# Scatters of the sorted batches in steps of two from the start of the hinge, row loads ahead of the output weights, and post and router steps at other places

## The chip, the cores and the metric

The kernel runs on one core of a Trainium2 chip. The metric is the device time of one execution in microseconds (us). The kernel before takes 419.83 us (median of 3 runs, 417.79 to 421.66). The profiled execution, from which all rows below come, took 418.17 us, of which the trace spans 416.4 us.

## The reference

One decoder layer on 4 batches of 512 tokens with 128 features, in fp32: a state-space mixer, cross attention, and a mixture of 8 experts of which each token uses two. Only the last part matters here:

```python
scores = (jnp.einsum('btd,ed->bte', x, router_w) + router_b) / temp
gates = _sinkhorn(scores)                      # 3 rounds over experts and tokens
topk_vals, topk_idx = jax.lax.top_k(gates, K)  # K = 2
topk_gates = topk_vals / (jnp.sum(topk_vals, axis=-1, keepdims=True) + 1e-08)
g = jax.nn.relu(jnp.einsum('btd,edf->btef', x, wg))
p = jnp.einsum('btd,edf->btef', x, wp)
all_out = jnp.einsum('btef,efd->bted', g * p, wo)
gathered = jnp.take_along_axis(all_out, topk_idx[..., None], axis=2)
expert_out = jnp.sum(gathered * topk_gates[..., None], axis=2)
return x + expert_out
```

## The kernel before, in words

**Engines and order.** One list, `STEPS`, holds (name, batch, number) in program order. Each engine's program walks this list and issues its own part of each step, so a step's place in the list is its place in the queue of every engine that has a part in it: TensorE (PE), VectorE (DVE), ScalarE (ACT), GpSimd (POOL) and the DMA queue of SyncE (SP). Engines wait for one another by semaphores alone. The list is built from tables of slots written out by hand (`POST_AT`, `ROUTER_AT`, `TAIL_AT` and so on).

**Attention, batch by batch.** For each batch there is a pass over scores for the row maxima (`scores_max`), then a pass of 20 units `scores` (TensorE L1651 to L1658, ScalarE takes the exponent into `prob`, L896). After each 5 units comes one of four groups: `weigh` (TensorE into pC, L1670 and L1673), `copy_group` (ScalarE, L903), `by_token` (TensorE transposes, L1430), `attn_norm` (VectorE). Into these passes other steps of the batches before and after are placed. `post` of a batch is what follows attention: `attn_T`, `attn_hi`, `attn_lo`, `out_product`, `x2`, the layer norm (`norm_stats`, `norm_scale` on GpSimd, `norm`, `norm_T`, `hi`, `lo`), `logits` and `residual` (GpSimd).

**Routers.** The router runs on three groups: group 0 is batches 0 and 1, group 1 is batch 2, group 2 is batch 3. Its steps are a chain over VectorE, ScalarE and TensorE: `expert_max` to `expert_log`, `col_max_T` (TensorE L1726), `col_max`, `col_max_back` (TensorE L1732), `col_shift`, `col_exp`, then three rounds `col_sum` (TensorE L1741), `col_norm`, `row_norm` (VectorE L1393 to L1407), and `gates` in three parts.

**Two ways through the experts.** Batches 0 and 1 are sorted by expert: `rank` and `place` work out a row for each pick of each token, and 16 indirect DMAs of GpSimd (`scatter`, L729, 128 rows of 516 bytes each) write the tokens to `sort_scr` in DRAM. 23 tiles of 128 sorted rows then come back in six chunks: `load_rows` (SP queue, L600, 258 KB each), `sort_T` (transposes into pA by TensorE L1766, split into two halves by ScalarE L925 and VectorE L1331; GpSimd copies the row numbers, L738), `tile_up` (L325 to L327 with the weights of the tile's expert), `tile_hid_T` (L1790), `tile_down` (L1489, whose rows GpSimd scatters to `out_scr`, L746). Chunks lie in three slots, so chunk 4 reuses the slot of chunk 1. Batches 2 and 3 go densely through all 8 experts: 32 units of `expert_up` (6 matmuls of 512 columns) and `expert_down` (3, L1472 to L1475), with VectorE (L1314, L1320), ScalarE and GpSimd (L956, L767) between the two.

**Gates of the dense batches.** For batch 2 and for batch 3, `gates_T` transposes the gates (TensorE L1805), ScalarE copies them (L918), and the SP queue writes them to `w_scr` (L621) and then fetches each of the 8 rows back to all partitions, 256 KB each (`fetch_gate`, L557). Fetches of even and odd experts count on two semaphores, and each waits until the one two before it has landed, so the queue stands still in between:

```python
            def fetch_gate(b, e):
                before = (E // 2) * (b - DENSE0) + e // 2
                if before > 0:
                    sp.wait_ge(s_wide[e % 2], 16 * before)
...
                    sp.wait_ge(s_wrow, b)
                    sp.dma_start(w_scr[E * (b - 1):E * b, :], w_rows).then_inc(s_wscr, 16)
                    sp.wait_ge(s_wscr, 16 * b)
...
                    for e in range(E):
```

**The hinge.** This is the stretch from the last batch's scores (from 244 us) over its last group to the first tiles (from 280 us). There the queue of SP holds `load_wo_f` (the output weights of the sorted experts, two DMAs of 512 KB, which waits for all scores) and then `load_rows` 0 to 2, each of which waits until the one before has landed. After the hinge come the tile loop, with the tail of batch 3's `post`, router 1 and the first half of router 2 at slots `TAIL_AT`, `ROUTER1_AT`, `ROUTER2_AT` (a number is the tile behind which a step stands), and the dense units, with the rest of router 2 (`REST2_AT`) and `combine` (VectorE adds the sorted batches' rows).

Of the kernel before, what the change touches and what calls it, by code (L numbers as in the profile page):

```python
# [5 lines left out]
P = 128  # L6
# [17 lines left out]
def build_decoder(nc, x, ctx_seq, mask, Win, bin_, Bp, Cp, Dp, Wout, bout, Wq, bq, Wk, bk, Wv, bv,  # L24
                  Wo, bo, router_w, router_b, temperature, wg, wp, wo, out):
    NB, S, D = x.shape
    KEYS = ctx_seq.shape[1]
    INNER, STATE = Bp.shape
    E, _, FF = wg.shape
    H = 16  # L30
    DK = D // H
    T = S // P
# [18 lines left out]
    GB = GRP[0][1]  # L51
    DENSE0 = GB
    PICKS = 2
    NT = (PICKS * GB * S + E * (P - 1)) // P
# [9 lines left out]
    with ExitStack() as ctx:  # L64
# [3 lines left out]
        def sem(name):  # L68
            return ctx.enter_context(nc.semaphore(name))
# [120 lines left out]
        def normed_of(b):  # L190
# [83 lines left out]
            for n in ("ln_stats", "ln_mean_var", "ln_var_eps", "ln_rstd", "ln_done", "act_transposed",  # L274
# [23 lines left out]
        (s_filled, s_sortc, s_wof, s_seen, s_pos, s_extb, s_in, s_sorted, s_meta, s_sortT, s_sortsplit,  # L298
         s_tileup, s_relu, s_tilehid, s_ht, s_hc, s_tiledown, s_y, s_picked, s_comb) = (
            sem(n) for n in ("sort_rows_blank", "sort_consts", "w_o_f32_in", "picks_ranked_step", "place_step",  # L300
                             "second_copy", "rows_scattered", "sorted_in", "row_ids_copied", "sorted_transposed",
# [3 lines left out]
        s_back = [sem("tile_outputs_scattered%d" % i) for i in range(2)]  # L305

# [17 lines left out]
        def three_pass(eng, out_ap, lhs_hi, lhs_lo, rhs_hi, rhs_lo, start=True, stop=True):  # L324
# [38 lines left out]
                     [0, 1, 2, 3, 4, 5, 7, 9, 11, 13, 25, 25, 26, 30, 26, 34])  # L363


        TAIL_AT = [-1, 0, 0, 1, 2, 2, 2, 4, 6, 6, 6, 12, 8]
        ROUTER1_AT = [0, 0, 1, 1, 2, 3, 3, 5, 5, 5, 7, 7, 8, 9, 9, 10, 11, 11, 12, 13, 14, 16]
        ROUTER2_AT = [14, 14, 15, 15, 16, 18, 18, 19, 19, 20, 21, 21, 22]
        REST2_AT = [1, 1, 2, 3, 3, 4, 5, 6, 8]
# [30 lines left out]
        def last_group(b):  # L400
            return [("weigh", b, G - 1), ("copy_group", b, G - 1), ("by_token", b, G - 1), ("attn_norm", b, G - 1)]

        def router(grp):
            steps = [(name, grp, 0) for name in (
                "expert_max", "expert_exp", "expert_sum", "expert_ln", "expert_log", "col_max_T", "col_max",
                "col_max_back", "col_shift", "col_exp", "col_sum", "col_norm")]
            for it in range(1, SINKHORN_ITERS):
                steps += [("row_norm", grp, it), ("col_sum", grp, it), ("col_norm", grp, it)]
            steps += [("gates", grp, 0), ("gates", grp, 1), ("gates", grp, 2)]
            if grp > 0:  # L410
                return steps + [("gates_T", grp, 0)]
            return steps + [("rank", grp, 0)] + [("place", grp, i) for i in range(4)] + [
                ("scatter", grp, i) for i in range(GB)]
# [13 lines left out]
        for b in range(NB):  # L427
# [32 lines left out]
            if b == NB - 2:  # L460
                place(router(0)[:len(ROUTER_AT[0])], ROUTER_AT[0])
            elif b == NB - 1:
                place([("load_wo", 0, i) for i in range(WO_STEPS)], WO_AT[0])
                place([("split_wo", 0, i) for i in range(WO_STEPS)], WO_AT[1])
                place(router(0)[len(ROUTER_AT[0]):], ROUTER_AT[1])
            for g in range(G - 1):
                place([("weigh", b, g), ("copy_group", b, g), ("by_token", b, g), ("attn_norm", b, g)],
                      [B0 + 5 * g + n for n in GROUP_AT])
# [4 lines left out]
        left_t = [[] for _ in range(NT + 1)]  # L473
        left_u = [[] for _ in range(UNITS + LAG)]
        r2 = router(2)
        for steps, at, left in ((post(NB - 1), TAIL_AT, left_t), (router(1), ROUTER1_AT, left_t),
                                (r2[:len(ROUTER2_AT)], ROUTER2_AT, left_t), (r2[len(ROUTER2_AT):], REST2_AT, left_u),
                                ([c[1:] for c in COMBINE_AT], [c[0] for c in COMBINE_AT], left_u)):
            for step, i in zip(steps, at, strict=True):
                left[i].append(step)  # L480
        before = left_t.pop()
# [44 lines left out]
        def _(sp):  # L526
# [33 lines left out]
            for step, b, n in STEPS:  # L560
# [23 lines left out]
                elif step == "load_wo_f":  # L584

                    sp.wait_ge(s_sb, NSB * NB)
# [4 lines left out]
                elif step == "load_rows":  # L591
# [3 lines left out]
                    if b > 0:  # L595
                        sp.wait_ge(s_sorted, 16 * b)
                    if b >= NSLOT:
# [4 lines left out]
                                 ).then_inc(s_sorted, 16)  # L602
# [73 lines left out]
        def _(pool):  # L676
# [12 lines left out]
            for step, b, n in STEPS:  # L689
# [30 lines left out]
                elif step == "scatter":  # L720
# [5 lines left out]
                    for t in range(T):  # L726
                        for k in range(PICKS):
                            blk = t * GB + n
                            pool.indirect_dma_start(  # L729
                                out=sort_scr[:, :],  # L730
                                out_offset=bass.IndirectOffsetOnAxis(ap=pick_row[k][:, blk:blk + 1], axis=0),
                                in_=ext[:, k, n * T + t, :], in_offset=None,
                                bounds_check=NT * P - 1, oob_is_err=False).then_inc(s_in, 16)
                elif step == "sort_T":

                    t0, nt = CHUNKS[b]
                    pool.wait_ge(s_sorted, 16 * (b + 1))
# [687 lines left out]
        def _(pe):  # L1425
# [70 lines left out]
            for step, b, n in STEPS:  # L1496
# [262 lines left out]
                elif step == "sort_T":  # L1759
                    _, nt = CHUNKS[b]  # L1760
                    pe.wait_ge(s_sorted, 16 * (b + 1))
# [84 lines left out]
```

## Time and profile before

| | us |
|---|---|
| median of 3 runs | 419.83 |
| profiled execution, the run | 418.17 |
| profiled execution, span of the trace | 416.4 |
| TensorE busy | 340.2 (82%) |
| VectorE busy | 244.6 (59%) |
| ScalarE / GpSimd busy | 149.0 / 145.7 |
| first tile's product starts | 279.94 |
| dense units start | 334.27 |

How to read it: the span is the time from the first to the last instruction; the run's time has 1.8 us more. TensorE's records carry the moment at which an instruction is taken up; their ends are modelled. A row of the timeline gives start, duration, engine, line and operation, and in brackets how long the engine was idle before it and what ended that. "remote" or "another core or an unknown queue" is a release that no record explains.

### The profile page before, as it was taken

Reading aid. Unit: us, or ns where it says so; the run is one execution under the profiler, and the core shown is the slowest. Engines: PE = TensorE matmul, PEld = TensorE weight load, DVE = VectorE, ACT = ScalarE, POOL = GpSimd, SP = SyncE. Lnnn points to the kernel's source line nnn. Section 1 sums busy time; section 2 is a strip of 40 time slices with the busy share of each in tenths; the row PEclk is TensorE's granted clock in tenths of the full one; section 3 lists DMA queues with packets and bytes.
Section 4 is the critical chain, followed back from the end, with each engine's and each line's share of the span. In section 5 each row is a group of like instructions: output and inputs, shape, how many; then the busy total and the mean of one; then the engine's idle time right before and its main releaser. Section 6 shows DMA issues by size and latency. Waiting matters only on the chain.

```text
span 416.4 us, 5836 instructions
## 1 busy us (share of the span) xinstructions
PE 340.2 (82%) x1873; PEld 217.9 (52%) x1873; DVE 244.6 (59%) x669; ACT 149.0 (36%) x298; POOL 145.7 (35%) x179
## 2 busy tenths in 40 slices
PE   1555659679987999887987798667989899899995
PEld 1333436354454644552545543225877677588883
DVE  6585385862198833873348872114446378986662
ACT  2503403815645166104522143512535421223221
POOL 7331222562022140003003148501254574466563
PEclk9985595859999999998998698986899998999998
DMA  4302760431003353063001001161100521242000
GB/s 107 71 1 76 175 201 1 100 67 40 2 0 89 73 143 49 2 151 86 18 2 50 2 17 49 53 166 51 33 23 24 184 65 52 78 153 76 25 2 25
DMA packets 31402, 26.88 MB, mean 65 GB/s; under 512 B 5856, under 2 KB 28066, under 8 KB 31157
## 3 DMA queue, kind: packets, MB, share of 16 engines
q1 hardware_dynamic: 29741, 24.20, 22.3%
q0 software_dynamic: 1248, 2.11, 1.5%
q8 instruction: 16, 0.26, 0.3%
q10 hardware_dynamic: 384, 0.20, 0.2%
q14 instruction: 13, 0.11, 0.1%
HBM read 19.53 MB, written 7.23 MB: 64 GB/s over the span
## 4 chain that ended last, share of the span: by engine, by line
PE 58%; DVE 21%; issue 7%; ACT 4%; DMA 4%; POOL 3%; another core or an unknown queue 1%; ACTq 1%; SPq 0%; POOLq 0%; DVEq 0%
DVE nmax_mask L1264 6%; PE pS L1658 4%; PE pC L1673 4%; PE pC L1670 4%; PE pS L1655 3%; PE pS L325 3%; PE pS L1489 3%; PE pS L327 3%; PE pS L326 3%; PE pS L1622 2%; PE pS L1625 2%; PE pG L1430 2%; DMA q_stack<-mT 2%; PE pT L1566 1%; PE pT L1741 1%
## 5 line engine op out<-in xcount | busy, mean ns | idle before, releaser
L1264 DVE TENSOR_REDUCE nmax_mask<-pS 128x3 f32<-128x462 f32 (+1 forms) x96 | 52.4, 577 | 18.0 <-PE pS L1625 17.7
L896 ACT ACTIVATE prob<-pS 128x512 f32<-128x512 f32 x80 | 43.3, 599 | 39.5 <-PE pS L1658 38.1
L1622 PE MATMUL pS<-k_stack,q_stack 72*128 72x154 bf16 x256 | 36.7, 250 | 3.3 <-DMA q_stack<-q_scr 3.2
L767 POOL TENSOR_TENSOR xi_lo<-late,xi_hi 128x512 fp32r<-128x512 f32 x22 | 28.6, 1301 | 21.5 <-ACT xi_hi L956 21.5
L1625 PE MATMUL pS<-mbias,ident_bf 128*128 128x462 bf16 (+1 forms) x96 | 36.1, 377 | 0.0
L746 POOL DMA_INDIRECT out_scr<-expert_y,meta x23 | 22.6, 983 | 24.6 <-ACT expert_y L945 19.5
L1622 PEld LDWEIGHTS pS<-k_stack,q_stack 72*128 72x128 bf16 x256 | 22.0, 108 | 11.7 <-issue 6.1
L1619 PE MATMUL pS<-mbiasT,ident_bf 128*128 128x128 bf16 x72 | 17.6, 245 | 12.0 <-DVE nmax_mask L1264 11.9
L956 ACT CAST xi_hi<-late 128x512 fp32r<-128x512 f32 x22 | 13.6, 620 | 37.3 <-DVE late L1320 37.3
L1285 DVE RECIPROCAL rz<-pG 128x16 f32<-128x16 f32 x16 | 4.1, 255 | 37.5 <-PE pG L1430 37.5
L1655 PE MATMUL pS<-q_stack,k_stack 75*128 75x512 bf16 x64 | 25.4, 397 | 0.0
L1658 PE MATMUL pS<-mbiasT,ident_bf 128*128 128x512 bf16 x64 | 25.3, 395 | 0.0
L772 POOL TENSOR_SCALAR ffn_veps<-ffn_mv 128x4 f32<-128x4 f32 x4 | 0.9, 227 | 66.8 <-DVE ffn_mv L1199 66.8
L1320 DVE TENSOR_TENSOR late<-late,pS 128x512 f32<-128x512 f32 x32 | 22.0, 688 | 2.6 <-PE pS L327 0.6
L788 POOL TENSOR_TENSOR xi_lo<-late,xi_hi 128x512 fp32r<-128x512 f32 x8 | 10.1, 1276 | 33.5 <-ACT xi_hi L877 33.5
L1670 PE MATMUL pC<-prob,v_rem 128*128 128x512 f32 x32 | 18.0, 647 | 3.1 <-issue 2.0
L903 ACT COPY ctxg<-pC 128x512 f32<-128x512 f32 x16 | 9.4, 585 | 30.5 <-PE pC L1673 25.3
L1619 PEld LDWEIGHTS pS<-mbiasT,ident_bf 128*128 128x128 bf16 x72 | 7.7, 106 | 21.5 <-DVE nmax_mask L1264 18.0
L1673 PE MATMUL pC<-prob,v_main 128*32 128x512 f32 x128 | 18.7, 658 | 0.0
L729 POOL DMA_INDIRECT sort_scr<-late,pick_row x16 | 15.9, 991 | 4.6 <-issue 4.6
L1632 PE MATMUL pS<-mbiasT,ident_bf 128*128 128x512 bf16 x64 | 16.5, 403 | 0.6 <-DVE nmax_mask L1264 0.6
L761 POOL TENSOR_TENSOR q_stack<-ctx_in,q_stack 128x512 fp32r<-128x512 f32 x4 | 5.1, 1280 | 33.8 <-ACT q_stack L912 33.8
(391 smaller groups left out, 869.3 us busy)
## 6 DMA issues: line engine op xcount, KB each, us to landing
prob<-w_scr SPq DMA_DIRECT2D x16, 256.0 KB
q_stack<-q_scr SPq DMA_DIRECT2D x9, 384.0 KB
q_scr<-q_parts SPq DMA_DIRECT2D x12, 128.0 KB, 2.4
k_stack<-k_scr SPq DMA_DIRECT2D x36, 40.0 KB
sort_scr<-blank SPq DMA_DIRECT2D x5, 258.0 KB, 5.4
q_stack<-sort_scr SPq DMA_DIRECT2D x5, 258.0 KB, 2.8
res<-in_x_dram SPq DMA_DIRECT2D x4, 256.0 KB, 4.9
prob<-in_L_ffn_wg_dram SPq DMA_DIRECT2D x1, 1024.0 KB, 5.8
```

What stands on the lines that cost most here:

```text
L746: pool.indirect_dma_start(out=out_scr[:, :], out_offset=bass.IndirectOffsetOnAxis(ap=meta[:, j:j + 1].bitcast(I32), axis=0), in_=expert_y[ ...
L767: pool.tensor_tensor(hid_lo[u % NHID], hid[:, u % 2, :], f32(hid_hi[u % NHID]), ALU.subtract).then_inc(s_hidlo, 1)
L896: act.activation(prob[:, (NSB * b + n) % NBUF, :], score_bank(b, NSA + n)[:, :], ACT.Exp).then_inc(s_exp, 1)
L1264: dve.tensor_reduce(nmax[:, qt, hs[0]:hs[-1] + 1], score_bank(b, n)[:, 0:len(hs) * KEYS].rearrange("p (h k) -> p h k", k=KEYS), AX.X, ALU. ...
L1320: dve.tensor_tensor(hid[:, u % 2, :], gated[:, u % 2, :], pUp[u % 2][:, :], ALU.mult).then_inc(s_hid, 1)
L1619: pe.matmul(dst[:, 0:P], ident_bf[:, :], mbiasT[:, 0:P], start=True, stop=True, skip_group_check=True)
L1622: pe.matmul(dst[:, i * KEYS:(i + 1) * KEYS], q_stack[b % 2][0:STACK, h, qt * P:(qt + 1) * P], k_stack[b % 2][0:STACK, h, 0:KEYS], start=(i ...
L1625: pe.matmul(dst[:, 0:len(hs) * KEYS].rearrange("p (h k) -> p h k", k=KEYS), ident_bf[:, :], mbias[:, qt, :].unsqueeze(1).broadcast_to([P, ...
L1655: pe.matmul(dst[:, :], k_stack[b % 2][:, 4 * g + j, 0:K0], q_stack[b % 2][0:DEEP, 4 * g + j, :], start=True, stop=False, skip_group_check= ...
L1658: pe.matmul(dst[:, :], ident_bf[:, :], bias[:, :], start=False, stop=True, skip_group_check=True).then_inc(s_sb, 1)
L1670: pe.matmul(pC[:, :], v_rem[:, b % 2, n, :, :].rearrange("p j v -> p (j v)"), prob[:, u0 % NBUF, :], start=True, stop=False, skip_group_ch ...
L1673: last = pe.matmul(pC[Q * j:Q * (j + 1), :], v_main[:, b % 2, 4 * n + j, :], prob[:, (u0 + 1 + j) % NBUF, :], start=False, stop=True, skip ...
```

## The change

It does the following.

- The scatters of group 0 become eight steps of two DMAs, one step per block of 128 tokens, instead of two steps of eight. The first stands directly behind `place` 0 1, ahead of `x2` and the layer norm of batch 2; the others follow between the first scores. `place` 0 3 moves up beside them, and `residual` of batch 2 now follows the last scatter.
- `load_rows` 0 and 1 stand ahead of `load_wo_f` in the SP queue, and the wait for all scores moves from `load_wo_f` to `load_rows` 0. Rows of even and odd chunks count on two semaphores, so chunk 1 no longer waits for chunk 0 to land.
- Of router 1 (batch 2), the first 13 steps move from the tile loop into the scores of batch 3, five more stand in the hinge (one pair of them between `weigh` and `by_token` of the last group), and only `gates` and `gates_T` stay in the tile loop, at tiles 4 to 7 instead of 12 to 16.
- `post` of batch 3 begins in the hinge: `out_product`, `x2` and the layer norm's first steps stand ahead of `tile_up` 0.
- All of router 2 but `gates_T` moves into the tile loop (tiles 7 to 22); `REST2_AT` keeps one step at dense unit 8.

```diff
-                     [0, 1, 2, 3, 4, 5, 7, 9, 11, 13, 25, 25, 26, 30, 26, 34])
+                     [0, 1, 2, 3, 4, 5, 7, 9, 11, 13, 25, 25, 27, 28, 25, 27, 27, 27, 28, 28, 29, 29])
...
-                ("scatter", grp, i) for i in range(GB)]
+                ("scatter", grp, i) for i in range(T * GB)]
...
-        STEPS += last_group(NB - 1)[:1] + [("load_wo_f", 0, 0)]
-        STEPS += [("load_rows", c, 0) for t0, c in first_up.items() if t0 < LOAD_AHEAD]
-        STEPS += last_group(NB - 1)[1:] + before
-        STEPS += [("sort_T", 0, 0), ("sort_T", 1, 0)]
+        STEPS += last_group(NB - 1)[:1] + [("load_rows", c, 0) for t0, c in first_up.items() if t0 < LOAD_AHEAD]
+        STEPS += [("load_wo_f", 0, 0)] + last_group(NB - 1)[1:2] + wait0 + last_group(NB - 1)[2:]
+        STEPS += wait1 + [("sort_T", 0, 0)] + wait2 + [("sort_T", 1, 0)] + wait3
...
-                    sp.wait_ge(s_sb, NSB * NB)
...
-                    if b > 0:
-                        sp.wait_ge(s_sorted, 16 * b)
+                    if b == 0:
+                        sp.wait_ge(s_sb, NSB * NB)
+                    if b >= 2:
+                        sp.wait_ge(s_sorted[b % 2], 16 * (b // 2))
...
-                    for t in range(T):
-                        for k in range(PICKS):
-                            blk = t * GB + n
...
+                    blk = (n % T) * GB + n // T
+                    for k in range(PICKS):
```

`wait0` to `wait3` are the steps that `TAIL_AT` and `ROUTER1_AT` put at -4 to -1.

The first place is the queue of GpSimd in the hinge; `second_copy`, `place_step` and `sort_rows_blank` are what the scatters wait for. Before:

```order
L772 TENSOR_SCALAR ffn_veps<-ffn_mv 128x4 [waits ffn_ln_mean_var]
L775 TENSOR_TENSOR ffn_rstd<-ffn_veps,neghalf 128x4 [waits ffn_ln_var_eps]
L729 DMA sort_scr<-late,pick_row 2944x129 [waits second_copy,place_step,sort_rows_blank]
L729 DMA sort_scr<-late,pick_row 2944x129 x7
L798 TENSOR_TENSOR res<-x,xn_post 128x512 [waits ffn_ln_done]
L729 DMA sort_scr<-late,pick_row 2944x129 x8
L738 COPY meta<-q_stack 128x4 [waits sorted_in] x2
```

And of the change:

```order
L730 DMA sort_scr<-late,pick_row 2944x129 [waits second_copy,place_step,sort_rows_blank]
L730 DMA sort_scr<-late,pick_row 2944x129
L773 TENSOR_SCALAR ffn_veps<-ffn_mv 128x4 [waits ffn_ln_mean_var]
L776 TENSOR_TENSOR ffn_rstd<-ffn_veps,neghalf 128x4 [waits ffn_ln_var_eps]
L730 DMA sort_scr<-late,pick_row 2944x129 x14
L799 TENSOR_TENSOR res<-x,xn_post 128x512 [waits ffn_ln_done]
L739 COPY meta<-q_stack 128x4 [waits sorted_in0]
```

Two scatters now stand ahead of the layer norm's two instructions, 14 stand behind them without a break, and the residual follows all 16.

The second place is the SP queue from the hinge to the end of the tile loop; L600 (L602) are the six row loads, L589 the output weights, L621 (L623) the gates of batch 2 on their way to DRAM, L557 (L558) their eight fetches, L613 (L615) the first rows for `combine`. Before:

```order
L589 DMA q_stack<-in_L_ffn_wo_dram 128x8x128 x2
L600 DMA q_stack<-sort_scr 128x4x129 x5
L600 DMA q_stack<-sort_scr 128x3x129
L621 DMA w_scr<-nmax_mask 8x512
L557 DMA prob<-w_scr 128x512 x8
L613 DMA ctx_in<-out_scr 128x4x128 x2
```

And of the change:

```order
L602 DMA q_stack<-sort_scr 128x4x129 x2
L589 DMA q_stack<-in_L_ffn_wo_dram 128x8x128 x2
L602 DMA q_stack<-sort_scr 128x4x129 x2
L623 DMA w_scr<-nmax_mask 8x512
L558 DMA prob<-w_scr 128x512 x8
L602 DMA q_stack<-sort_scr 128x4x129
L602 DMA q_stack<-sort_scr 128x3x129
L615 DMA ctx_in<-out_scr 128x4x128 x2
```

The row loads of chunks 0 and 1 moved ahead of the output weights, and those of chunks 4 and 5 now stand behind the gates' write and all eight fetches.

The third place is TensorE's queue at the last group of batch 3 (L1671 and L1674 are `weigh`, L1431 transposes, L1742 `col_sum` of router 1, L1767 `sort_T`); before, the same stretch had no `col_sum`, and both `sort_T` followed `attn_T` at once. Of the change:

```order
L1671 MATMUL pC<-prob,v_rem 128x512
L1674 MATMUL pC<-prob,v_main 32x512 x4
L1742 MATMUL pT<-route_gate,all_ones 128x8 x4
L1431 MATMUL pG<-ident,ctxg 128x128 x4
L1431 MATMUL pG<-ident,cn 128x128 x4
L1742 MATMUL pT<-route_gate,all_ones 128x8 x4
L1767 MATMUL pA<-ident,q_stack 128x128 x4
L326 MATMUL pC<-proj_hi,act_post_hi 128x128
```

A `col_sum` now stands between `weigh` and its transposes and another behind `attn_T`, and `out_product` (the last row is its first matmul) stands ahead of the first tile.

## Rows read from the trace of the kernel before

**Rows 1.** The page's head.

```profile
span 416.4 us, 5836 instructions
```

**Rows 2.** The chain that ended last, in the hinge: start, us, what.

```profile
263.83 4.24 another core or an unknown queue
...
270.45 2.03 PE pC L1670 x2
...
276.26 0.66 PE pG L1430 x4
```

**Rows 3.** The timeline of the hinge.

```profile
241.80 0.38 DVE L1084 TENSOR_SCALAR pick_row<-pick_at 128x8 int32<-128x8 f32 x2
...
245.72 1.25 POOL L729 DMA_INDIRECT sort_scr<-late,pick_row  x1 [0.20 <-issue]
...
257.36 0.99 POOL L729 DMA_INDIRECT sort_scr<-late,pick_row  x1 [0.17 <-issue]
...
263.88 1.06 PE L1673 MATMUL pC<-prob,v_main 128*32 128x512 f32 x8
...
266.31 0.97 POOL L729 DMA_INDIRECT sort_scr<-late,pick_row  x1 [0.30 <-issue]
268.09 0.58 ACT L903 COPY ctxg<-pC 128x512 f32<-128x512 f32 x1 [3.69 <-remote]
...
268.90 0.99 SPq L589 DMA_DIRECT2D q_stack<-in_L_ffn_wo_dram  x2
...
275.38 0.19 POOL L738 COPY meta<-q_stack 128x4 f32<-128x4 f32 x1 [8.10 <-DMA q_stack<-sort_scr]
...
279.94 0.49 PE L325 MATMUL pS<-wgp_hi,xi_hi 128*128 x1 [0.48 <-issue]
```

**Rows 4.** The page's DMA issues: count, size, us from issue to landing.

```profile
q_stack<-sort_scr SPq DMA_DIRECT2D x5, 258.0 KB, 2.8
```

**Rows 5.** Stretches: us, PE, PEld, DVE, ACT, POOL busy, granted clock, DMA.

```profile
275.00:280.00 5.00, 2.35 (x17) 1.68 (x17) 1.24 (x3) 1.08 (x2) 0.38 (x2) 1.00 0.33 82
280.00:285.00 5.00, 4.86 (x17) 3.65 (x18) 2.61 (x7) 1.66 (x6) 0.00 (x0) 0.58 0.31 80
285.00:290.00 5.00, 3.09 (x10) 2.14 (x11) 2.67 (x13) 0.77 (x2) 0.36 (x2) 0.74 0.19 50
```

**Rows 6.** The timeline of the tile loop.

```profile
289.83 0.27 PE L1726 MATMUL pT<-ident,col_max 128*8 128x128 f32 x1 [1.91 <-DVE col_max L1370]
...
290.81 0.64 PE L325 MATMUL pS<-wgp_hi,xi_hi 128*128 x1 [0.24 <-issue]
...
311.99 0.48 PE L325 MATMUL pS<-wgp_hi,xi_hi 128*128 x1
...
314.02 0.48 PE L325 MATMUL pS<-wgp_hi,xi_hi 128*128 x1
...
316.97 0.48 PE L325 MATMUL pS<-wgp_hi,xi_hi 128*128 x1
...
320.24 0.29 SPq L621 DMA_DIRECT2D w_scr<-nmax_mask  x1
...
321.70 12.30 SPq L557 DMA_DIRECT2D prob<-w_scr  x8
...
334.27 0.48 PE L325 MATMUL pA<-x_hi,wgp_hi 128*128 128x512 f32 x1
```

**Rows 7.** The timeline of the first dense units.

```profile
339.89 0.40 PE L1472 MATMUL pS<-xi_hi,q_stack 128*128 128x512 f32 x1
...
341.97 2.04 DVE L1407 TENSOR_TENSOR route_gate<-route_gate,rcol_lse 128x32 f32<-128x32 f32 x1
...
344.15 1.03 PE L1741 MATMUL pT<-route_gate,all_ones 128*128 128x8 f32 x8 [0.87 <-DVE route_gate L1407]
...
363.79 0.40 PE L1472 MATMUL pS<-act_hi,q_stack 128*128 128x512 f32 x1
...
365.87 0.40 PE L1472 MATMUL pS<-xi_hi,q_stack 128*128 128x512 f32 x1
```

More of the change, by code:

```diff
@@ L305, in build_decoder @@
         s_back = [sem("tile_outputs_scattered%d" % i) for i in range(2)]
+        s_sorted = [sem("sorted_in%d" % i) for i in range(2)]
         def q_bank(b):
@@ L465, in build_decoder @@
                 place(router(0)[len(ROUTER_AT[0]):], ROUTER_AT[1])
+                place(router(1)[:len(ROUTER1_AT[0])], ROUTER1_AT[0])
             for g in range(G - 1):
@@ L470, in build_decoder @@
             STEPS += [step for slot in slots for step in slot]
-        left_t = [[] for _ in range(NT + 1)]
+        left_t = [[] for _ in range(NT + 4)]
         left_u = [[] for _ in range(UNITS + LAG)]
         r2 = router(2)
-        for steps, at, left in ((post(NB - 1), TAIL_AT, left_t), (router(1), ROUTER1_AT, left_t),
+        for steps, at, left in ((post(NB - 1), TAIL_AT, left_t), (router(1)[len(ROUTER1_AT[0]):], ROUTER1_AT[1], left_t),
                                 (r2[:len(ROUTER2_AT)], ROUTER2_AT, left_t), (r2[len(ROUTER2_AT):], REST2_AT, left_u),
@@ L480, in build_decoder @@
                 left[i].append(step)
-        before = left_t.pop()
+        wait0, wait1, wait2, wait3 = (left_t[i] for i in (-4, -3, -2, -1))
         first_up = {t0: c for c, (t0, _) in enumerate(CHUNKS)}
-        STEPS += last_group(NB - 1)[:1] + [("load_wo_f", 0, 0)]
-        STEPS += [("load_rows", c, 0) for t0, c in first_up.items() if t0 < LOAD_AHEAD]
-        STEPS += last_group(NB - 1)[1:] + before
-        STEPS += [("sort_T", 0, 0), ("sort_T", 1, 0)]
+        STEPS += last_group(NB - 1)[:1] + [("load_rows", c, 0) for t0, c in first_up.items() if t0 < LOAD_AHEAD]
+        STEPS += [("load_wo_f", 0, 0)] + last_group(NB - 1)[1:2] + wait0 + last_group(NB - 1)[2:]
+        STEPS += wait1 + [("sort_T", 0, 0)] + wait2 + [("sort_T", 1, 0)] + wait3
         def dense(u):
@@ L725, in _ @@
                         pool.wait_ge(s_extb, (PICKS + 1) * GB)
-                    for t in range(T):
-                        for k in range(PICKS):
-                            blk = t * GB + n
[L729 to L733, printed above, removed]
+                    blk = (n % T) * GB + n // T
+                    for k in range(PICKS):
+                        pool.indirect_dma_start(
+                            out=sort_scr[:, :],
+                            out_offset=bass.IndirectOffsetOnAxis(ap=pick_row[k][:, blk:blk + 1], axis=0),
+                            in_=ext[:, k, n, :], in_offset=None,
+                            bounds_check=NT * P - 1, oob_is_err=False).then_inc(s_in, 16)
                 elif step == "sort_T":
                     t0, nt = CHUNKS[b]
-                    pool.wait_ge(s_sorted, 16 * (b + 1))
+                    pool.wait_ge(s_sorted[b % 2], 16 * (b // 2 + 1))
                     pool.tensor_copy(meta[:, t0:t0 + nt], sorted_rows[b % NSLOT][:, 0:nt, D]).then_inc(s_meta, 1)
@@ L1760, in _ @@
                     _, nt = CHUNKS[b]
-                    pe.wait_ge(s_sorted, 16 * (b + 1))
+                    pe.wait_ge(s_sorted[b % 2], 16 * (b // 2 + 1))
                     if b > 0:
```

14 lines of the change are left out of this document (7 added, 7 removed).

## Prediction

> **What bounds the kernel now.** I read the page first, then the chain of waits through the hinge, the timelines of the hinge, the tile loop and the first dense units, and the busy time by stretch. The span is 416.4 us [rows 1]; the run's own time is 418.17, the median of the runs shown 419.83. Three stretches lose time, and the change touches all three.
>
> First the hinge. There the chain holds 4.24 us that no record explains [rows 2], the last `weigh` at 270.45 and `attn_T` at 276.26 [rows 2], and the rows of chunk 0, which GpSimd sees at 275.38 after 8.10 us of waiting [rows 3]. The first tile starts at 279.94 [rows 3]. Of the 15 us from 275 to 290 TensorE is busy for 10.3, and its clock is at the lower of its two levels (1.2 GHz) for much of it: 0.58 and 0.74 in two stretches of 5 [rows 5]. Of its idle time 1.91 is a wait for router 1's `col_max` [rows 6].
>
> Second the tile loop, from tile 4 at 290.81 to the dense units at 334.27 [rows 6]. It is bound by TensorE: a clean pair of tiles takes 316.97 - 314.02 = 2.95.
>
> Third the first dense units. A steady unit takes 365.87 - 363.79 = 2.08, but the eight from 339.89 to 363.79 take 23.9 where 16.6 would do [rows 7]. The reader sees why in two rows: a VectorE instruction of router 2 on 32 columns stands for 2.04 us, and TensorE's `col_sum` then waits 0.87 for it and takes 1.03 [rows 7].
>
> **Part 1: the scatters.** `pick_row` is there at 242.2, and the first scatter went out at 245.72 [rows 3]. Scatters follow each other by (266.31 - 257.36) / 7 = 1.28. Sixteen take 20.5; with the layer norm's two instructions between (taken as 1.5, and nothing hangs on it) the last ends at 242.2 + 20.5 + 1.5 = 264.2 where it ended at 267.3. These 3 us are worth nothing by themselves: `load_rows` 0 now also waits for all scores, and SP saw these at 268.90 [rows 3].
>
> **Part 2: rows ahead of the output weights.** Issued at 268.9 and alone, chunk 0 lands after 2.8 [rows 4], at 271.7, and chunk 1 half a microsecond later. So the rows stop being late. What is late next is the last group, whose `attn_T` stands ahead of `sort_T` in TensorE's queue. The output weights, behind the rows, still land ten microseconds before `tile_down` 0 asks for them.
>
> **Part 3: router 1 and the post steps.** Thirteen steps of router 1 join the last scores, and two more `col_sum` of 1.03 [rows 7] with their small VectorE steps stand in the chain around `attn_T`. Their cost lies between 0 (TensorE is idle for 2.65 of 5 us from 275 [rows 5], and in the 4.24 of [rows 2]) and 4 (three `col_sum` of 1.03 and a microsecond of VectorE). I take 1.5, nearer to the idle time: `attn_T` at 277.8. From there to tile 4 it was 290.81 - 276.26 = 14.55. The 1.91 for `col_max` goes, and about one more of the wait for chunk 1; `out_product` and the layer norm only change places. Tile 4 then starts at 277.8 + 14.55 - 2.9 = 289.4, 1.4 earlier.
>
> **Part 4: the SP queue, which I hold to decide.** `gates_T` of batch 2 now stands at tile 7. From tile 4 to ScalarE's copy of the gates there are one and a half pairs (4.4), a `sort_T`, `logits` and the transposes (2.6 together, an estimate from the tile pair's matmuls), so the write of the gates is issued at about 289.4 + 7.0 = 296.4. It was at 320.24 [rows 6]. From that issue to the end of the eighth fetch's issue the queue took 334.00 - 320.24 = 13.8, since each fetch waits for the one two before it [rows 6]. Before, no row load stood behind it. Now those of chunks 4 and 5 do. `load_rows` 4 goes out at 310.2. Alone it would land after 2.8 [rows 4]; behind the 1 MB of weights chunk 0 took 275.38 - 268.90 = 6.5 [rows 3]. Here half as much lies ahead; I take 4.0. With `sort_T` (0.6) tile 13 starts at 310.2 + 4.0 + 0.6 = 314.8, where it started at 311.99 [rows 6]. TensorE, which has `sort_T` 4 next in its queue from about 305, stands still for some 9 us, and GpSimd stands too, at the copy of the row numbers.
>
> The Trainium skill (DMA: Bandwidth & Descriptors, section Queues, rings and completion order) says that on each DMA engine descriptors of one ring are taken in ring order. By that rule chunk 4 moves only after the last two fetches, and the 2.8 would be out of the question; without it tile 13 would start 1.2 us earlier. Chunk 0's 6.5 against 2.8 in the trace agrees.
>
> **Part 5: from tile 13 to the end.** Before, it was 334.27 - 311.99 = 22.3 to the dense units [rows 6]. Two more `col_sum` of router 2 come in (2.1), the `gates_T` transposes and `col_max_T` are out by then (-1.0). After idle time of this size the clock is low: around the hinge's idle stretch (0.42 + 0.26) x 5 = 3.4 us were lost to it [rows 5]; I take 2.0. So 25.4, and the dense units start at 340.2, 5.9 later than before.
>
> In the dense units the 7.3 us beyond the steady rate [rows 7] go, but for the transposes of the gates and VectorE's `combine` (left at 1.5), and the `col_sum` ahead of 339.89 goes too (1.0): 6.8 earlier. Bounds are 4, if `combine` alone keeps VectorE behind, and 8.3, if nothing stays.
>
> **The sum.** +5.9 - 6.8 = -0.9: the span 415.5, this run 417.3, and with the median's distance 418.9. I give 418, between the two. No change is told from one of under 1% here, about 4.2 us; by this sum most of what hinge and dense units give is spent in one wait in the middle.
>
> **Rivals.**
>
> *The hold is shorter.* If the hinge runs at the upper level throughout (3.4 us [rows 5]) the gates go out at 293; if chunk 4 lands in 2.8 tile 13 starts at 293 + 13.8 + 2.8 + 0.6 = 310.2, and without a low clock the dense units at 310.2 + 23.4 = 333.6. Then -0.7 - 6.8 = -7.5, about 411. For it: the hinge has fewer pauses. Against: the pauses between scores stay, and a long wait still comes.
>
> *There is no hold.* If chunk 4 were there when TensorE comes to it, tile 13 would start at 305 and all of it would count: 305 + 23.4 = 328.4, -5.9 - 6.8 = -12.7, about 406. Only the order of the SP queue speaks against it, and strongly.
>
> *Slower: TensorE's signals come late while scatters run.* The last product of the third `weigh` was over at 263.88 + 1.06 = 264.94, but ScalarE, idle, took it up at 268.09, "remote" [rows 3]; that makes the 4.24 us of [rows 2]. In the trace it happens towards the end of a row of eight scatters. Now 14 run without the residual between them, while router 1's passes between TensorE, VectorE and ScalarE (`col_max_T`, `col_max_back`, `col_sum`) go back and forth in the same stretch. Each late signal costs 268.09 - 264.94 = 3.15. One more would be lost in the idle time; from two on the path it decides: -0.9 + 6.3 = +5.4, about 424. Against it: the scatters end 3 us earlier, so the last group may run free of them, which would give 3 us back.
>
> [...]
>
> *It doesn't do what it says* is in the sum: the scatters begin earlier, but no row arrives earlier for it.
>
> **How the numbers follow.** The forecast has 0.50, the shorter hold 0.24, no hold 0.08, late signals 0.18. So faster by over 1% has 0.32, within 1% 0.50, slower 0.18. The range must reach into the shorter hold and the late signals: 411 to 424.5. It also covers the bounds of part 3 (0 to 4), of the landing (2.8 to 6.5) and of the dense units (4 to 8.3). The likeliest case alone would be 415 to 421.
>
> **What would show it.** Right: the first scatter at 242; `load_rows` 0 at 269 and landed by 272; in the SP queue the first fetch near 298 and `load_rows` 4 near 310; TensorE idle for 7 to 10 us ahead of the `sort_T` of chunk 4; the first dense units at about 2.1 each. Wrong: a wait below 3 us there, which would make the kernel faster by over 1%; a first tile later than 284 or waits marked "remote" of more than 6 us in sum between 244 and 270, which would make it slower; dense units that still lose 5 us, with VectorE waiting behind GpSimd.

## The result, and the profile after

The changed kernel takes 427.26 us (median of 10 runs, 424.05 to 429.84), the kernel before 419.26 (10 runs): a ratio of 1.019 (95% interval 1.0148 to 1.0232). It is slower by 1.9%, where I had forecast no change that can be told, and it lies above the range. The profiled execution took 427.74 us; its span is 9.6 us longer than in [rows 1].

```profile
span 426.0 us, 5834 instructions
```

Rows chosen from the timeline of the hinge of the changed kernel (start, duration, engine, line, operation, in brackets the idle time ahead and what ended it) answer to [rows 3]. The first and the last row of `prob` stand for the first and the last score units; "x7" or "x2" is that many instructions in a row, half a microsecond apart.

```profile
244.01 0.38 DVE L1085 TENSOR_SCALAR pick_row<-pick_at 128x8 int32<-128x8 f32 x2
245.32 1.25 POOL L730 DMA_INDIRECT sort_scr<-late,pick_row  x1 [11.84 <-issue]
247.34 3.54 ACT L897 ACTIVATE prob<-pS 128x512 f32<-128x512 f32 x7 [4.21 <-PE pS L1659]
...
259.78 1.07 PE L1674 MATMUL pC<-prob,v_main 128*32 128x512 f32 x8
...
263.08 0.60 ACT L897 ACTIVATE prob<-pS 128x512 f32<-128x512 f32 x1 [4.32 <-remote]
...
264.56 0.42 PE L1727 MATMUL pT<-ident,col_max 128*8 128x128 f32 x1
265.18 0.60 ACT L897 ACTIVATE prob<-pS 128x512 f32<-128x512 f32 x1 [1.51 <-PE pS L1659]
...
266.25 0.97 POOL L730 DMA_INDIRECT sort_scr<-late,pick_row  x1 [0.30 <-issue]
...
269.43 0.58 ACT L904 COPY ctxg<-pC 128x512 f32<-128x512 f32 x1 [3.65 <-remote]
269.55 0.28 DVE L1377 TENSOR_REDUCE ecol_max<-pT 8x1 f32<-8x128 f32 x1 [7.70 <-remote]
...
279.00 1.09 ACT L897 ACTIVATE prob<-pS 128x512 f32<-128x512 f32 x2 [0.64 <-PE pS L1659]
279.48 0.92 SPq L602 DMA_DIRECT2D q_stack<-sort_scr  x2
282.63 0.18 POOL L739 COPY meta<-q_stack 128x4 f32<-128x4 f32 x1 [14.12 <-DMA q_stack<-sort_scr]
...
284.93 0.66 PE L1431 MATMUL pG<-ident,cn 128*128 128x128 f32 x4 [1.19 <-DVE cn L1291]
```

The reader sees the first loss here. `load_rows` 0 goes out at 279.48, right behind the last score; the wait for all scores, which it now holds, ended at 268.90 before [rows 3]. Between 244 and 270 us four waits are now marked "remote", 18.5 us in sum, of which the three longest are shown (4.32, 3.65 and 7.70); the last two ended together some 2.3 us behind the last scatter (266.25 + 0.97 = 267.22). Before there were three, 9.7 us in sum: 3.7 [rows 3], 0.9, and 5.1 of VectorE.

These are idle times, and the lateness is another number. The copy `ctxg` at 269.43 waits for a product whose record ends at 259.78 + 1.07 = 260.85, 8.6 us earlier, though ScalarE had other work until 265.78; VectorE's reduction at 269.55, ahead of which VectorE was idle, waits for one that ends at 264.98, 4.6 us earlier. In between, at 265.18, ScalarE took up a newer product of TensorE without such a delay. The rows themselves land quickly: GpSimd sees them 3.15 us after the issue.

The timeline of the tile loop and of the first dense units, which answers to [rows 6, 7]:

```profile
296.11 0.49 PE L326 MATMUL pS<-wgp_hi,xi_hi 128*128 x1
...
304.09 0.29 SPq L623 DMA_DIRECT2D w_scr<-nmax_mask  x1
...
305.57 11.70 SPq L558 DMA_DIRECT2D prob<-w_scr  x8
...
317.43 0.92 SPq L602 DMA_DIRECT2D q_stack<-sort_scr  x2
322.00 1.12 PE L1767 MATMUL pA<-ident,q_stack 128*128 128x128 f32 x4 [10.32 <-DMA q_stack<-sort_scr]
322.86 0.79 PE L326 MATMUL pS<-wgp_hi,xi_hi 128*128 x1
...
351.01 0.78 PE L326 MATMUL pA<-x_hi,wgp_hi 128*128 128x512 f32 x1
...
356.18 0.40 PE L1473 MATMUL pS<-xi_hi,q_stack 128*128 128x512 f32 x1
358.26 0.40 PE L1473 MATMUL pS<-xi_hi,q_stack 128*128 128x512 f32 x1
```

Tile 4 starts at 296.11, the gates are written at 304.09, their eight fetches keep the queue until `load_rows` 4 goes out at 317.43, and TensorE stands still for 10.32 us ahead of `sort_T` 4. Tile 13 starts at 322.86, the dense units at 351.01, and these run at the steady rate from the first on (358.26 - 356.18 = 2.08). The busy time by stretch around the wait (columns as in [rows 5]: us, busy time of PE, PEld, DVE, ACT and POOL, granted clock, DMA):

```profile
315.00:320.00 5.00, 0.00 (x0) 0.00 (x0) 0.00 (x0) 0.00 (x0) 0.00 (x0) 0.50 0.62 190
320.00:325.00 5.00, 3.00 (x10) 2.09 (x10) 0.74 (x2) 0.97 (x2) 0.19 (x1) 0.50 0.28 83
325.00:330.00 5.00, 5.00 (x25) 4.45 (x25) 1.00 (x4) 1.84 (x5) 1.49 (x2) 0.69 0.04 13
```

For five microseconds no engine does anything. Then TensorE works again, but at the lower of its levels until after 325. From 322.00 on, where it takes up work, 0.50 x 3.0 + 0.31 x 5 = 3.1 us are lost to the clock in these two last stretches.

Beside the forecast (moments of one execution, us):

| | before | forecast | after |
|---|---|---|---|
| first `prob` of the pass | 245.12 | as before | 247.34 |
| row load 0 issued | (wait over at 268.90) | 269 | 279.48 |
| tile 4 starts | 290.81 | 289.4 | 296.11 |
| gates written | 320.24 | 296.4 | 304.09 |
| row load 4 issued | (not held) | 310.2 | 317.43 |
| tile 13 starts | 311.99 | 314.8 | 322.86 |
| dense units start | 334.27 | 340.2 | 351.01 |
| span | 416.4 | 415.5 | 426.0 |

No moved step stands ahead of the moment in the first row, so I do not count its 2.2 us as an effect of the change; the granted clock from 235 to 240 was 0.56 in this execution and 0.86 before. It isn't shown that the change has no part in it: in the executions below the moment lay between 246.09 and 248.95, and only once, with 243.75, as early as before. I therefore compare hinges by the time from the first to the last start of `prob`: 269.79 - 245.12 = 24.7 before, 279.50 - 247.34 = 32.2 after.

### The profile page after: what moved, and what is told of

The parts are those of the page before. It is cut to its first block, busy times and chain, and to the rows that moved or that the text cites. A ratio compares the mean times of both kernels' runs of the same rounds, so it can differ in the third digit from the quotient of the medians.

```text
span 426.0 us, 5834 instructions
## 1 busy us (share of the span) xinstructions
PE 340.2 (80%) x1873; PEld 220.7 (52%) x1873; DVE 238.8 (56%) x669; ACT 149.6 (35%) x298; POOL 146.4 (34%) x179
## 4 chain that ended last, share of the span: by engine, by line
PE 55%; DVE 18%; issue 10%; DMA 6%; ACT 4%; POOL 4%; another core or an unknown queue 1%; SPq 1%; ACTq 0%; POOLq 0%; DVEq 0%
DVE nmax_mask L1265 5%; PE pS L1659 4%; PE pC L1674 4%; PE pC L1671 4%; PE pS L1656 3%; PE pS L326 3%; PE pS L327 2%; PE pS L328 2%; PE pG L1431 2%; PE pS L1623 2%; PE pS L1490 2%; PE pS L1626 2%; PE pA L326 1%; PE pT L1567 1%; PE pT L1742 1%
## 5 line engine op out<-in xcount | busy, mean ns | idle before, releaser
L747 POOL DMA_INDIRECT out_scr<-expert_y,meta x23 | 22.5, 980 | 27.8 <-ACT expert_y L946 22.2
L1659 PE MATMUL pS<-mbiasT,ident_bf 128*128 128x512 bf16 x64 | 26.1, 408 | 0.0
L1671 PE MATMUL pC<-prob,v_rem 128*128 128x512 f32 x32 | 18.2, 653 | 1.6 <-issue 1.3
L1286 DVE RECIPROCAL rz<-pG 128x16 f32<-128x16 f32 x16 | 4.1, 255 | 25.1 <-PE pG L1431 22.3
L1674 PE MATMUL pC<-prob,v_main 128*32 128x512 f32 x128 | 17.8, 629 | 0.0
L1315 DVE SCALAR_TENSOR_TENSOR late<-pA,prob 128x512 f32<-128x512 f32 x16 | 11.1, 691 | 11.8 <-PE pA L328 11.0
```

Source lines behind the costliest of these rows:

```text
L747: pool.indirect_dma_start(out=out_scr[:, :], out_offset=bass.IndirectOffsetOnAxis(ap=meta[:, j:j + 1].bitcast(I32), axis=0), in_=expert_y[ ...
L1659: pe.matmul(dst[:, :], ident_bf[:, :], bias[:, :], start=False, stop=True, skip_group_check=True).then_inc(s_sb, 1)
L1671: pe.matmul(pC[:, :], v_rem[:, b % 2, n, :, :].rearrange("p j v -> p (j v)"), prob[:, u0 % NBUF, :], start=True, stop=False, skip_group_ch ...
L1674: last = pe.matmul(pC[Q * j:Q * (j + 1), :], v_main[:, b % 2, 4 * n + j, :], prob[:, (u0 + 1 + j) % NBUF, :], start=False, stop=True, skip ...
```

## The experiments

All but the last were timed in rounds with the kernel before on the same chip; e1 to e4, e5 to e8 and e9 to e11 ran on three chips, on which the kernel before took 419.48, 420.23 and 421.06 us. e10 is told of below. Ratios are to the kernel before, with their 95% interval; "first to last prob" and the tile starts are from the profiled execution of each.

| kernel | us | ratio | first to last prob | tile 13 | dense units |
|---|---|---|---|---|---|
| after | 427.26 | 1.019 (1.015 to 1.023) | 32.2 | 322.86 | 351.01 |
| gates behind the row loads (e1) | 413.95 | 0.989 (0.983 to 0.995) | 32.3 | 311.64 | 336.77 |
| router 1 behind the scores (e2) | 426.75 | 1.016 (1.011 to 1.022) | 29.6 | 324.66 | |
| scatters as before (e3) | 421.98 | 1.005 (1.001 to 1.010) | 26.5 | 316.60 | 344.70 |
| e1 and e2 (e4) | 414.09 | 0.990 (0.982 to 0.997) | 29.6 | 312.24 | |
| e1 and e3 (e5) | 409.46 | 0.980 (0.968 to 0.993) | 27.7 | 305.85 | 331.81 |
| e1, one break in the scatters (e6) | 406.26 | 0.969 (0.960 to 0.978) | 25.3 | 304.93 | 330.43 |
| e5, output weights first (e7) | 411.57 | 0.981 (0.972 to 0.991) | 26.6 | 308.30 | |
| e5 and e2 (e8) | 413.85 | 0.985 (0.973 to 0.998) | 25.9 | 308.66 | |
| e1, residual ahead of the row (e9) | 413.53 | 0.983 (0.976 to 0.990) | 31.9 | 310.64 | |
| e1, two short breaks (e10) | 407.28 to 414.67 | undecided | | | |
| e1, scatters behind the scores (e11) | 416.84 (one run) | | 18.9 | 314.97 | |

The length of the pass comes from one execution each, but kernels that share the order of the pass agree within 1.2 us: 32.2 and 32.3 (after, e1), 29.6 twice (e2, e4), 26.5, 27.7 and 26.6 (e3, e5, e7).

### The hold in SP's queue (e1)

```diff
-                elif step == "gates_T":
+                elif step == "gates_out" or (step == "gates_T" and b > 1):
...
+        left_t[14].append(("gates_out", 1, 0))
```

Only SP knows the new step; it stands behind `load_rows` 5.

> The changed kernel with one edit: in SP's queue alone, the write of batch 2's gates and its eight fetches stand behind the row loads of chunks 4 and 5 again; every other engine's order is that of the changed kernel. Hold theory (the order of SP's queue makes TensorE's 10.3 us wait ahead of sort_T 4): row load 4 goes out before 311, the wait for it falls below 2 us, tile 13 starts near 312.5 instead of 322.9, the low clock behind the pause goes too, and the time falls by 9 to 12, to 415 to 418. Rival (something else is late at tile 13 anyway, router 2's col_max_back or GpSimd's scatters): the wait only changes its name and the time falls by less than 4. Rival (the score chain alone makes the loss against before): less than 2.

It took 413.95 us, 13.3 less than the changed kernel and 1.1% less than the kernel before. Row load 4 is there when TensorE comes to it: tile 13 starts at 311.64, and the same stretches read

```profile
315.00:320.00 5.00, 4.67 (x33) 4.16 (x32) 1.72 (x7) 2.67 (x8) 2.21 (x3) 1.00 0.52 182
320.00:325.00 5.00, 4.22 (x28) 3.27 (x26) 2.36 (x10) 2.12 (x6) 2.80 (x4) 1.00 0.10 34
```

TensorE is busy, at the upper level. The saving is larger than the wait of 10.3: tile 13 comes 322.86 - 311.64 = 11.2 earlier, and from it to the dense units it takes 25.1 us instead of 28.2, since the clock stays up. The hold theory holds, and was even too modest (9 to 12 expected); both its rivals fall. The hinge is as it was (32.3).

### Router 1 among the scores (e2, e4)

```diff
-        ROUTER1_AT = ([35, 35, 36, 36, 37, 40, 40, 42, 42, 42, 44, 44, 45], [-4, -4, -4, -3, -3, 4, 5, 6, 7])
+        ROUTER1_AT = ([35, 35, 36, 36, 37, 46, 46], [-4, -4, -4, -4, -4, -4, -3, -3, -3, -2, -2, 4, 5, 6, 7])
```

> The changed kernel with router 1's steps from col_max_T on taken out from between the last scores: col_max_T and col_max stand behind the last score, the rest around the last group; the five steps on VectorE and ScalarE before that, the scatters and SP's queue stay as they are. Score-chain theory (TensorE, which takes its instructions in order, stands at router 1's products with the last scores behind them, and row load 0 waits for the last score): the last prob falls from 279.5 to 271 to 274, row load 0 goes out right behind it, the gates are written 3 to 6 us earlier and the time falls by 3 to 6, to 421 to 424. Unbroken-row theory (14 scatters in a row make the signals late, whatever stands in TensorE's queue): the last prob stays within 2 us and the time within 2.

> The edits of the first two together. If hold and score chain are separate costs in series, both savings add: 12 to 17 less than the changed kernel, 410 to 415, below the kernel before (419). If the hold was hidden behind the score chain or the other way round, it is no better than the better of the two, 415 to 418.

The last `prob` came 2.6 us nearer to the first, and the time did not move: 426.75. The steps now stand around the last group, and tile 0 starts 43.6 us after the first `prob` (292.55 - 248.95) where it was 42.9. Together with e1 it gave nothing either (414.09 against 413.95). So my theory that router 1's products in TensorE's queue make the loss falls; by these two kernels they cost about the same at either place.

### The row of scatters (e3)

```diff
-                     [0, 1, 2, 3, 4, 5, 7, 9, 11, 13, 25, 25, 27, 28, 25, 27, 27, 27, 28, 28, 29, 29])
+                     [0, 1, 2, 3, 4, 5, 7, 9, 11, 13, 25, 25, 26, 30, 26, 26, 26, 26, 34, 34, 34, 34])
```

> The changed kernel with the scatters and the last placing step as before the change: eight, the residual addition, eight, the first behind the layer norm's scaling. Unbroken-row theory: one late signal less on the path (4.5 us, the one of col_max_T at 264.98), the last prob 4 us earlier, the time 3 to 5 lower, 422 to 424. Score-chain theory: the scatters only end 1 us later, late signals move but stay; time within 2 of 427.

The time fell by 5.3 us to 421.98, and the first-to-last time from 32.2 to 26.5, with router 1 still among the scores:

```profile
246.09 3.54 ACT L897 ACTIVATE prob<-pS 128x512 f32<-128x512 f32 x7 [4.21 <-PE pS L1659]
...
271.31 1.84 ACT L897 ACTIVATE prob<-pS 128x512 f32<-128x512 f32 x3
```

That is the unbroken-row theory's forecast. Against 24.7 before, this leaves 1.8 us for router 1, and up to 3.0 by e5, whose pass has the same order.

### What in the row it is (e6, e9, e10, e11)

Four kernels on the base of e1. e6 keeps the early start and puts the last eight scatters behind one instruction of GpSimd, the residual addition, which so stands behind the eighth scatter:

```diff
-                     [0, 1, 2, 3, 4, 5, 7, 9, 11, 13, 25, 25, 27, 28, 25, 27, 27, 27, 28, 28, 29, 29])
+                     [0, 1, 2, 3, 4, 5, 7, 9, 11, 13, 25, 25, 27, 28, 25, 27, 27, 27, 31, 31, 31, 31])
```

> e1 with the early start of the scatters kept (two ahead of the layer norm's scaling), but the residual addition standing behind the eighth scatter instead of behind the sixteenth: 2, scaling, 6, residual, 8. Theory that the break decides (a pause of 1.3 us lets the late signals through, so the lateness starts afresh): as fast as e5, 408 to 411, the first-to-last prob within 28 us. Rival, that the early start decides (scatters beside the first scores): no better than e1, 413 to 415, with 32 us from first to last prob.

It took 406.26 us, 7.7 less than e1: 3.1% faster than the kernel before (2.2 to 4.0), and a little below the 408 to 411 expected. GpSimd's timeline shows the break:

```profile
255.94 0.97 POOL L731 DMA_INDIRECT sort_scr<-late,pick_row  x1 [0.30 <-issue]
256.91 1.30 POOL L800 TENSOR_TENSOR res<-x,xn_post 128x512 f32<-128x512 f32 x1
258.38 0.99 POOL L731 DMA_INDIRECT sort_scr<-late,pick_row  x1 [0.17 <-issue]
...
267.32 0.97 POOL L731 DMA_INDIRECT sort_scr<-late,pick_row  x1 [0.30 <-issue]
275.22 0.18 POOL L740 COPY meta<-q_stack 128x4 f32<-128x4 f32 x1 [6.93 <-DMA q_stack<-sort_scr]
```

The last scatter is even later than in the changed kernel (267.32), and the rows come 7 us earlier. The table of waits from 246 to 282 us, rows named "remote" alone (engine, tile, line, us in total, times, longest), for e1, then e6:

```profile
DVE ecol_max L1378 <- remote: 7.7, 1, 7.7
ACT prob L898 <- remote: 4.7, 1, 4.7
ACT ctxg L905 <- remote: 3.7, 1, 3.7
DVE rz L1287 <- remote: 2.9, 1, 2.9
```

```profile
DVE logit L1346 <- remote: 5.5, 1, 5.5
DVE route_exp L1386 <- remote: 2.3, 1, 2.3
```

In e6 ScalarE, which works off the scores, has no such wait left. The list alone is no measure of the loss, though: e5, told of below, whose row has a break too, has six kinds of them, 19.9 us in sum, and a pass of 27.7.

e9 puts the same addition ahead of the third scatter, so that the 14 behind it stay in one row, and start at 252.13 instead of e1's 249.22:

```diff
+                    if n == 1:
+                        pool.wait_ge(s_xn["ffn"], T * (DENSE0 + 1))
+                        pool.tensor_tensor(res[:, DENSE0, :, :], x2[:, :, :], normed_of(DENSE0), ALU.add).then_inc(s_res, 1)
                     blk = (n % T) * GB + n // T
...
```

> e1 with the residual addition ahead of the third scatter: 2, scaling, residual, 14. It delays the 14 scatters about as much as e6 delays its last eight, but leaves them one row. Theory that the pause inside the row decides: as slow as e1, 413 to 416, first-to-last prob 31 to 34 us. Rival, that a later residual or the later end of the scatters makes e6 fast and not the pause: near e6, 405 to 409, 25 to 27 us.

It took 413.53, as e1, with 31.9 us from first to last `prob` and the longest waits of all; the three largest:

```profile
DVE ecol_max L1382 <- remote: 13.2, 1, 13.2
ACT prob L902 <- remote: 5.3, 3, 2.2
ACT ctxg L909 <- remote: 5.1, 1, 5.1
```

So neither an addition moved off the end of the row nor the later end of the scatters makes e6 fast, but the pause inside the row. Whether it is the shorter rows on either side of it or the moment in the pass at which it comes, no run here separates.

> e6 with the residual addition cut into two halves of 256 columns, one behind the sixth and one behind the twelfth scatter: 2, scaling, 4, half, 6, half, 4. If any pause of 0.6 us or more lets the late signals through: as fast as e6 or up to 3 faster, 403 to 407. If it must be 1.3 us: slower than e6, 408 to 414.

e10 cuts the addition into two halves, behind the sixth and the twelfth scatter. Its four runs lie between 407.28 and 414.67: too far apart to say whether two short pauses do what one of 1.3 us does. The ratio of its two lower runs, 0.972 (0.964 to 0.981), has an interval that overlaps those of both e6 and e9. It is left undecided.

e11 takes the scatters away from the scores. It has e9's order, and the third scatter waits for the last score:

```diff
+                    if n == 1:
+                        pool.wait_ge(s_sb, NSB * NB)
```

> e1 with the residual first and the last 14 scatters waiting for the last score, so that no scatter but the first two runs beside the scores. Theory that the scatters make TensorE's signals late: no wait named remote above 1 us between 252 and the last prob, and first-to-last prob of 21 to 24 us (20 scores with three groups, unhampered; before it was 24.7). Rival, that router 1's and the groups' waits themselves make it: still 28 or more. The rows come some 15 us later than in e1 and the time is longer, which says nothing on the theories.

```profile
247.57 3.54 ACT L904 ACTIVATE prob<-pS 128x512 f32<-128x512 f32 x7 [4.20 <-issue]
...
261.45 0.60 ACT L904 ACTIVATE prob<-pS 128x512 f32<-128x512 f32 x1 [0.49 <-PE pS L1666]
...
265.93 1.08 ACT L904 ACTIVATE prob<-pS 128x512 f32<-128x512 f32 x2 [0.64 <-PE pS L1666]
267.13 1.10 POOL L736 DMA_INDIRECT sort_scr<-late,pick_row  x1 [15.61 <-PE pS L1666]
...
289.15 0.19 POOL L745 COPY meta<-q_stack 128x4 f32<-128x4 f32 x1 [4.31 <-DMA q_stack<-sort_scr]
```

No wait from 252 us to the last `prob` is marked "remote", and the pass takes 18.9 us from first to last, with router 1 in it: 13.4 less than in e1, 13.0 less than in e9, whose order it shares, and 5.8 less than before the change, where scatters ran beside it too. It is also less than the 21 to 24 expected. The 13.4 us are not late signals alone. These are the stretches of the changed kernel, whose pass is as long as that of e1 (columns as above):

```profile
260.00:270.00 10.00, 3.67 (x15) 0.51 (x7) 1.27 (x6) 1.77 (x4) 6.98 (x7) 0.66 0.14 46
270.00:280.00 10.00, 9.78 (x41) 4.33 (x41) 1.89 (x10) 5.01 (x11) 0.00 (x0) 0.65 0.00 1
```

TensorE is busy for 3.67 us of the first ten and waits for the rest, and its granted clock falls to 0.66. From 270 to 280 it is busy nearly throughout, but at 0.65, which costs some 0.35 x 10 = 3.5 us more (an estimate). In e11 the clock is 1.00 from 250 to 270. The rows come at 289.15 where e1 had them at 282.15 (7 us later, not 15), and tile 13 3.3 us later than in e1.

The Trainium skill (VectorE: DVE Perf Modes, section on the TRN2 errata) warns that semaphore increments at a high rate from one engine can deadlock another, and that kernels with dense increments from several engines should space them. Of delays it says nothing, and no run here shows a deadlock; the runs go with the advice in so far as a pause in the row helps (e6). Whether the increments, the descriptors or the bytes of the scatters do it, no run here shows, nor whether it is TensorE's signal that is late or the end of the product itself, since the ends of its records are modelled.

### Two parts that were in doubt (e5, e7, e8)

> The edits of e1 (gates behind the row loads in SP's queue) and e3 (scatters as before the change) together. The hold (13.3 us in e1) and the unbroken row (5.3 in e3) lie in series: the score chain sets row load 0 and tile 1, the hold set tile 13. If they add: 414 - 5 = 409, between 407 and 411. If in e1 the tile loop had slack that the earlier rows only fill: 412 to 414. The last prob should be within 27 us of the first, as in e3 (26.5).

409.46: by the medians the two savings add nearly in full (17.8 us of 18.6), though the interval of the ratio overlaps that of e1. The pass took 27.7 us, a little over the 27 expected.

> e5 with the output weights ahead of the row loads in SP's queue again, as before the change; row load 0 still waits for the last score through them. Theory of the prediction (behind the weights chunk 0 lands 6.5 us after its issue instead of 2.8, but attn_T and its products stand ahead of sort_T 0 in TensorE's queue): GpSimd sees the rows about 3.5 us later than in e5, TensorE takes sort_T 0 at most 1 us later, time 0 to 1 more. Rival, rows decide the hinge: 3 to 4 us more.

e7 swaps the two steps in SP's queue:

```diff
-        STEPS += last_group(NB - 1)[:1] + [("load_rows", c, 0) for t0, c in first_up.items() if t0 < LOAD_AHEAD]
-        STEPS += [("load_wo_f", 0, 0)] + last_group(NB - 1)[1:2] + wait0 + last_group(NB - 1)[2:]
+        STEPS += last_group(NB - 1)[:1] + [("load_wo_f", 0, 0)] + [("load_rows", c, 0) for t0, c in first_up.items() if t0 < LOAD_AHEAD]
+        STEPS += last_group(NB - 1)[1:2] + wait0 + last_group(NB - 1)[2:]
```

It took 411.57; its interval overlaps that of e5, so the 2.1 us between the medians are not shown. It is more than the 0 to 1 us of my theory and less than the 3 to 4 of the rival, so the time decides between neither. The timelines tell more. First e5, then e7:

```profile
271.51 0.92 SPq L603 DMA_DIRECT2D q_stack<-sort_scr  x2
274.40 0.19 POOL L740 COPY meta<-q_stack 128x4 f32<-128x4 f32 x1 [8.46 <-DMA q_stack<-sort_scr]
280.68 1.09 PE L1768 MATMUL pA<-ident,q_stack 128*128 128x128 f32 x4
```

```profile
273.34 0.99 SPq L591 DMA_DIRECT2D q_stack<-in_L_ffn_wo_dram  x2
280.02 0.19 POOL L741 COPY meta<-q_stack 128x4 f32<-128x4 f32 x1 [11.03 <-DMA q_stack<-sort_scr]
282.50 1.09 PE L1769 MATMUL pA<-ident,q_stack 128*128 128x128 f32 x4
```

From the first issue to the rows it is 2.9 us with the rows first and 6.7 with the weights first (5.6 from the row load's own issue, at 274.43). But `sort_T` 0 follows the end of the scores by 9.2 us in both, 2.5 us after the rows even in e7. The rows gained 3.8 us that TensorE's `sort_T` 0 did not need.

> e5 with router 1's steps from col_max_T on behind the last scores as in e2. In e2 this brought the last prob 2.6 us nearer to the first, and tile 0 no earlier, since the steps then stand around the last group. Theory, they cost their 1 to 2 us wherever they stand in the hinge: within 1.5 us of e5. Rival, without late signals in their way they hide behind the row load: 2 to 4 us less than e5.

413.85 against 409.46, with intervals that overlap: no gain, so the rival falls. The theory had allowed 1.5 us; that moving router 1 behind the scores is worse is not shown either.

## Why the prediction was wrong, point by point

**The hold: right in kind and size.** The queue's own time from the gates' write to row load 4 was forecast as 13.8 and was 317.43 - 304.09 = 13.3; landing and `sort_T` as 4.6 and were 5.4; the wait as some 9 and was 10.3. The 6.5 us that I took for a landing behind 1 MB counted from the issue of the weights; from the row load's own issue, at 269.94, it was 5.4. The Trainium skill (DMA: Bandwidth & Descriptors, section Queues, rings and completion order) says that on each DMA engine the descriptors of one ring are taken in order, and was cited for a landing above 2.8 behind the fetches. The trace agrees: TensorE took up chunk 4 only 322.00 - 317.43 = 4.6 us after its issue. Transfers that only share the engines could look the same.

**The dense units: right.** Forecast 6.8 earlier; from their start to the last of their products it was 411.14 - 334.27 = 76.9 before and is 420.71 - 351.01 = 69.7, 7.2 less.

**Part 1: right by length, and the argument from it wrong.** The last scatter was to end at 264.2 and ended at 267.22, as before the change. But `pick_row` itself came 2.2 us later in this execution, and GpSimd began 0.9 us behind it; from the first scatter to the end of the last it took 21.9 us, where 22.0 were forecast. Counted from the first `prob`, the scatters ended at 19.9 us where they ended at 22.2 before, so they do end some 2.3 us earlier. The last group does run free of them, as I had hoped: none of its copies behind 270 us is marked "remote". The groups before it do not: their signals came late until 2.3 us behind the last scatter, and by then the pass had lost more than that gave back.

**Part 3: the step that failed.** I took `load_rows` 0 at 268.9 and `attn_T` at 277.8, with 1.5 us for router 1's steps. They came at 279.48 and 284.93, and tile 4 at 296.11 instead of 289.4. Of these 6.7 us, 2.2 stood ahead of the hinge in this execution. The rest lies in the pass over scores, to which the sum gave nothing for the 14 scatters in a row beside it: from first to last `prob` it takes 32.2 us instead of 24.7, and e3 gives 5.7 of these 7.5 back when the row is broken. What is left for router 1, 1.8 to 3.0 us, goes with the 1.5 taken and its bounds of 0 to 4. Row load 0 waits for the last score, and everything behind it, the gates' write at 304.09 among it, moved along; only from there to `attn_T` was it shorter than before, by 1.9 us (5.45 against 276.26 - 268.90 = 7.36).

**Part 5: a term too small.** I took 2.0 us for the low clock after the wait; it cost 3.1. From tile 13 to the dense units it took 28.2 us against the 25.4 forecast, and 25.1 in e1, without the wait: 3.0 less, about as much. The other 1.7 us lie in part 5's other terms, since without the clock it had 23.4 where e1 has 25.1.

**The sum.** Against the forecast, tile 4 is 6.7 later, the path from there to row load 4 0.5 longer, landing and `sort_T` 0.8, tile 13 to the dense units 2.8, and the dense units 0.4 shorter: +10.4, where the span missed by 426.0 - 415.5 = 10.5.

**The rivals.** What came about is the slower one: signals that come late while scatters run without a break, on top of the hold. I had priced it at two late signals, 6.3 us, and 424, and gave it 0.18. Its place was right, and so was its mechanism as far as the runs show it; the price left out the low clock that follows the waits. What I set against it, that the scatters end 3 us earlier, did not help. The rival without a hold was priced at 406, with tile 13 at 305 and the dense units at 328.4: e6, which removes hold and unbroken row, has 304.93, 330.43 and 406.26. That is luck in part, since e6's pass began 2.1 us later than the one I counted from.

**The signs.** Two of the signs that I had named for a slower kernel came: the first tile at 290.25, later than 284, and 18.5 us of waits marked "remote" where more than 6 were to count. But the kernel before has 9.7 us of such waits in the same stretch, so this second sign would have named it too.

## What to carry to other kernels

A transfer placed early in an in-order queue is paid by what stands behind it: the fetches of the gates went out 45 us before the dense units that use them began (305.57, 351.01), and cost 13 us (e1) because two row loads stood behind them. A pass that hands signals from one engine to the next at every step does not share its stretch with a long row of indirect DMAs for nothing; before you lengthen such a row, look in the trace for waits that no record explains, and try other work between its members, as in e6. And a forecast by one execution's times should add up the mechanisms which it thinks possible on one path, since they are not alternatives.

## What the runs showed of the hardware that I had not expected

The 14 scatters beside the scores cost 13.4 us, low clock included, of a pass that takes 18.9 without them (e11 against e1, one execution each), though no engine but GpSimd issues them. One pause of 1.3 us inside the row gave 7.7 us of the kernel's time back (e6 against e1), the same pause ahead of the row nothing (e9). The late signals come neither one by one nor in order: in the changed kernel a copy of ScalarE and a reduction of VectorE, which wait for products that ended 8.6 and 4.6 us earlier, were released at 269.43 and 269.55, some 2.3 us after the last scatter, while a product that ended in between was seen in time, at 265.18.
